# Block sparse attention: values projected for all tokens, and another order in a quad

## The chip, the cores and the metric

The kernel runs on one core of a Trainium2 chip. The metric is the device time of one execution in microseconds (us), as the median of the runs. TensorE (PE) multiplies matrices, VectorE (DVE), ScalarE (ACT) and GpSimd (POOL) work on rows of 128 partitions, SyncE (SP) issues transfers. TensorE writes into eight banks of 128 x 512 values each, from which VectorE and ScalarE read.

## The reference

Four decoder layers run one after the other over 2 batches of 512 tokens of 128 features, each with a self attention, a cross attention and a feed-forward of experts. The change touches one of the twelve stages, the self attention of the second layer. It is block sparse: tokens are taken in 16 blocks of 32, every block of queries picks 3 blocks of keys by the mean scores, and each of 16 heads of 8 features attends to those 96 keys.

```python
Q = heads(x @ W_Q)
K = heads(x @ W_K)
V = heads(x @ W_V)
Qp = Q.reshape(Bx, H, Tr, BM, D).mean(axis=3)
Kp = K.reshape(Bx, H, Tc, BN, D).mean(axis=3)
avg_sc = jnp.einsum('bhid,bhjd->bhij', Qp, Kp).mean(axis=(0, 1))
_, idx = jax.lax.top_k(avg_sc, k)
Ksel = Kb[:, :, idx]
Vsel = Vb[:, :, idx]
logits = jnp.einsum('bhtqd,bhtknd->bhtqkn', Qb, Ksel).reshape(Bx, H, Tr, BM, k * BN) * scale
P = jax.nn.softmax(logits, axis=-1)
Ob = jnp.einsum('bhtqs,bhtsd->bhtqd', P, Vsel.reshape(Bx, H, Tr, k * BN, D))
return O @ W_O
```

Here `x` is the layer-normalised input, and the result is added to the stream.

## The kernel before, in words

Every engine has its own list of instructions in a fixed order, and semaphores join them. Activations are held turned, features on the partitions and tokens along the row. All matrix products go through one helper (line 212), so their rows carry `L212`; transposes carry the line that calls them. A product of 32-bit values shows as two records, a transpose as one.

The stage (class `BlockSparseAttention` on top of `NarrowBlocks`) has three parts.

The **choice**: after the layer norm TensorE projects the queries of all tokens, multiplies the block means, projects the keys of all tokens (`tensor`, into banks 6 and 7), and scores the blocks. VectorE ranks them and writes the token number at which each chosen block starts. VectorE, ScalarE and POOL then each copy one of the three slots (`copy_chosen`, line 1280): 16 copies of 128 x 128 each, with the token number read into a register before each. A copy takes the chosen block of the normalised input and of the keys, for both batches at once. VectorE (two) and POOL (six) also lay the queries out in slots (`lay_queries`).

The **quads**: eight quads of 128 queries each, that is four blocks. For quad n TensorE makes `values(n)` (four products of the 96 chosen inputs with the values' weight, taken by ScalarE), `maxima(n)` (16 score products in four groups of 32 partitions, whose maxima VectorE takes, line 1160), `turn_peaks(n)` (four transposes of the maxima, line 1024, taken by ScalarE, line 1107), `shifted(n)` (the scores the other way round less their maxima, into banks 0 to 3, from which ScalarE takes four exponentials, line 1125), `sums(n)` and `weigh(n)` (the softmax's sums and the weighted values), and `project(n)`. Four heads share a group of 32 partitions, so the weighted values come in four slots, of which each partition needs one.  VectorE inverts the sums (line 1166), multiplies all four slots by them (line 1174), and the output projection sums over the slots with four weights that POOL masked before (line 1207). VectorE adds the result to the stream (line 1180).

The **order in a quad** is written out by hand. TensorE's is `shifted(n)`, `turn_peaks(n + 1)`, `sums(n - 1)`, `weigh(n - 1)`, `values(n + 2)`, `project(n - 2)`, `maxima(n + 2)`; ScalarE's is four exponentials of n, then the peaks of n + 1, then the values of n + 2; VectorE's is `normalise(n - 1)`, `add_projected(n - 2)`, `maxima(n + 2)`. All products but the shifted scores go round a ring of four banks, in the order that `quad_order` lists. A product that comes fifth waits until the first one's bank has been taken (`wait_free`), and `maxima` waits for the banks of all its four groups before the first of them.

Of the kernel before, what the change touches and what calls it, by code (L numbers as in the profile page):

```python
# [20 lines left out]
P = 128  # L21
B, S = 2, 512
N = B * S
# [845 lines left out]
class NarrowBlocks:  # L869
# [25 lines left out]
    def lay_out_core(self, at):  # L895
# [7 lines left out]
        self.rows = c.bent  # L903
        self.wo_slots, at = c.part(at, 4, D), at + 4 * D
# [3 lines left out]
        self.wo_ready = self.counting("k_slots_ready", 4)  # L908
# [3 lines left out]
        self.blocks_by_pool = c.sem("l1a_q_blocks_by_pool")  # L912
        self.shifted_ready = self.counting("shifted_scores_ready", 4 * self.QUADS)
# [13 lines left out]
    def quad_order(self):  # L927
# [15 lines left out]
        yield from project_out(last - 1) + project_out(last)  # L943
# [42 lines left out]
    def tensor_quads(self, pe):  # L986
        c, K = self.c, self.KEYS

        def keys(n):
            self.wait_free(pe, ("keys", n))  # L990
            c.mm(self.ring(("keys", n))[:, 0:4 * K], c.par("l1a", "wk"),
                 self.h_picked[:, n // 4, self.units(n), :, :].rearrange("p i s j -> p (i s j)")).then_inc(
                     self.ring_filled.semaphore, 1)
# [79 lines left out]
        pe.wait_ge(*self.wo_ready.at(4))  # L1073
# [77 lines left out]
    def vector_quads(self, dve):  # L1151
# [12 lines left out]
        def normalise(n):  # L1164
# [3 lines left out]
            self.wait_filled(dve, ("out", n))  # L1168
            if n >= 2:
                self.wait_filled(dve, ("projected", n - 2))  # L1170
            shape = [P, 4, 4, BLOCK]
            inverse = self.inverse[:, n % 2, :].rearrange("p (u q) -> p u q", u=4)
            spread = lambda ap: ap.rearrange("p (u j q) -> p u j q", j=4, q=BLOCK)
            v.tensor_tensor(spread(self.rows[:, n % 2, :]), spread(self.ring(("out", n))[:, :]),
                            inverse.unsqueeze(2).broadcast_to(shape), ALU.mult).then_inc(taken, 1)
# [2245 lines left out]
```

## Time and profile before

| | |
|---|---|
| median of 3 runs | 1423.19 us (1422.72 to 1436.85) |
| the profiled execution | 1427.33 us, span 1424.6 us |
| busy share of the span | PE 91%, DVE 52%, ACT 36%, POOL 17% |
| mean granted clock of TensorE | 0.922 of 2.4 GHz |
| this stage | about 267 us to 370 us; the quads from 293.96 us |

The span is the time from the first to the last instruction of the program in one profiled execution; all times within the trace count from its start. A busy TensorE is not one at its peak, since ends of products are modelled. The granted clock is either 1.00 (2.4 GHz) or 0.50 (1.2 GHz) at a moment; a value between is a mean over a stretch.

### The profile page before, as it was taken

To read this page: it belongs to the slowest core of one execution; us is meant where nothing else is said; L and a number is where in the kernel's file an instruction comes from. 1 tells how busy PE (TensorE), PEld (TensorE's weight loads), DVE (VectorE), ACT (ScalarE), POOL (GpSimd) and SP (SyncE) were. 2 spreads that over 40 slices of the span, in tenths; PEclk is the share of its full clock that TensorE was granted. 3 is DMA by queue.
4 is the path that set the end of the run, shared out by engine and by line. 5 is a ranking of instruction groups with operands and counts; after the bars stand their busy time and mean duration, and the time that the engine had idled before them with its cause. 6 is when DMAs were issued, how large, how long until landed. Compare 5 with 4: busy or idle time off the path is not lost.

```text
span 1424.6 us, 18774 instructions
## 1 busy us (share of the span) xinstructions
PE 1295.8 (91%) x6888; PEld 715.8 (50%) x6908; DVE 736.2 (52%) x2022; ACT 505.9 (36%) x1126; POOL 240.9 (17%) x298
## 2 busy tenths in 40 slices
PE   7999999759999999999899799999998855989999
PEld 4764444347645444466466435445554633546443
DVE  5754333424546333766675545434774697335433
ACT  3453222233245122165165155234355221023233
POOL 0224000120103000000000103898233021000000
PEclk9999999969889999999999789999899857887999
DMA  7000110100000100100000000110300010000010
GB/s 273 1 1 23 45 45 0 48 1 3 2 1 0 47 32 0 45 2 2 0 2 1 0 1 1 44 30 1 119 1 1 2 35 18 0 0 1 29 45 15
DMA packets 8266, 32.65 MB, mean 23 GB/s; under 512 B 1296, under 2 KB 2416, under 8 KB 7536
## 3 DMA queue, kind: packets, MB, share of 16 engines
q1 hardware_dynamic: 8176, 31.46, 6.2%
q8 instruction: 55, 0.90, 0.3%
q14 instruction: 35, 0.29, 0.1%
HBM read 30.67 MB, written 0.52 MB: 22 GB/s over the span
## 4 chain that ended last, share of the span: by engine, by line
PE 83%; DVE 7%; issue 6%; ACT 2%; POOL 1%; DVEq 0%; DMA 0%; POOLq 0%; SPq 0%; ACTq 0%
PE bank L212 76%; PE bank L548 3%; DVE arena L1160 1%; PE bank L1704 1%; PE bank L575 1%; POOL arena L3060 1%; PE bank L731 0%; POOL probs L3064 0%; PE bank L1024 0%; DVE arena L1849 0%; DVEq L1279 0%; PE bank L2040 0%; DMA early_params<-in_params_l0a 0%; DVE arena L324 0%; ACT hidden L2158 0%
## 5 line engine op out<-in xcount | busy, mean ns | idle before, releaser
L2617 DVE TENSOR_TENSOR arena<-arena,bank 128x512 f32<-128x512 f32 (+1 forms) x240 | 160.6, 686 | 286.5 <-PE bank L212 168.0
L212 PE MATMUL bank<-arena 128*32 128x16 f32 (+14 forms) x1972 | 255.2, 422 | 50.6 <-ACT probs L3003 14.3
L212 PE MATMUL bank<-h,expert_weights 128*128 128x512 f32 (+1 forms) x536 | 264.5, 598 | 0.0
L212 PE MATMUL bank<-arena,expert_weights 128*128 128x512 f32 (+1 forms) x480 | 237.8, 593 | 0.8
L212 PEld LDWEIGHTS bank<-arena 32*128 32x128 f32 (+5 forms) x1972 | 147.2, 194 | 117.7 <-issue 30.6
L212 PEld LDWEIGHTS bank<-h,expert_weights 128*128 128x128 f32 (+1 forms) x536 | 101.0, 190 | 125.3 <-issue 122.3
L212 PEld LDWEIGHTS bank<-arena,expert_weights 128*128 128x128 f32 (+1 forms) x480 | 91.0, 190 | 109.3 <-issue 95.2
L2506 ACT ACTIVATE arena<-bank 128x512 f32<-128x512 f32 (+1 forms) x112 | 66.9, 597 | 198.1 <-PE bank L212 198.1
L212 PE MATMUL bank<-scaled_h,expert_weights 128*128 128x512 f32 x168 | 85.8, 592 | 0.0
L2506 ACT ACTIVATE arena<-bank,params_l3f 128x512 f32<-128x512 f32 x64 | 44.0, 687 | 71.0 <-PE bank L212 71.0
L2506 ACT ACTIVATE arena<-bank,params_l2f 128x512 f32<-128x512 f32 x64 | 43.5, 687 | 66.1 <-PE bank L212 66.0
L2242 DVE CUSTOM_DVE_ANT_0 arena<-bank,arena 128x128 f32<-128x128 f32 (+3 forms) x128 | 56.6, 488 | 19.5 <-PE bank L212 19.1
L290 ACT ACTIVATE ln_squares<-bank 128x512 f32<-128x512 f32 (+1 forms) x32 | 18.2, 574 | 131.4 <-PE bank L212 131.4
L605 ACT ACTIVATE probs<-probs,peaks 128x128 f32<-128x128 f32 (+2 forms) x64 | 35.3, 551 | 79.4 <-DVE peaks L644 79.4
L622 POOL COPY arena<-l2a_recips 128x512 f32<-128x512 f32 x16 | 9.9, 616 | 299.2 <-DVE l2a_recips L653 299.2
L212 PE MATMUL bank<-arena,early_params 128*128 128x128 f32 (+3 forms) x186 | 52.8, 447 | 7.6 <-DVE arena L662 3.1
L2523 POOL TENSOR_TENSOR arena<-arena 128x512 f32<-128x512 f32 (+1 forms) x28 | 36.1, 1296 | 100.4 <-ACT arena L2512 100.4
L212 PEld LDWEIGHTS bank<-scaled_h,expert_weights 128*128 128x128 f32 x168 | 31.2, 186 | 40.9 <-issue 39.9
L212 PEld LDWEIGHTS bank<-arena,early_params 128*128 128x128 f32 (+1 forms) x186 | 34.3, 220 | 23.3 <-issue 14.6
L212 PE MATMUL bank<-h,early_params 128*128 128x512 f32 x96 | 44.3, 611 | 1.6 <-DVE x L675 0.8
L212 PE MATMUL bank<-consts,ln_rstd 128*128 128x128 f32 (+1 forms) x244 | 41.5, 339 | 2.6 <-DVE ln_rstd L311 1.6
L605 ACT ACTIVATE hidden<-hidden,peaks 128x128 f32<-128x128 f32 (+2 forms) x64 | 35.3, 552 | 19.8 <-DVE peaks L644 19.8
(340 smaller groups left out, 1823.1 us busy)
## 6 DMA issues: line engine op xcount, KB each, us to landing
expert_weights<-in_l0f_experts SPq DMA_DIRECT2D x8, 768.0 KB, 4.3
expert_weights<-in_l1f_experts SPq DMA_DIRECT2D x8, 544.0 KB, 3.8
expert_weights<-in_l2f_experts SPq DMA_DIRECT2D x8, 512.0 KB, 3.5
early_params<-in_dft SPq DMA_DIRECT2D x2, 2048.0 KB, 10.6
expert_weights<-in_l3f_experts SPq DMA_DIRECT2D x8, 512.0 KB, 3.5
early_params<-in_params_l2a SPq DMA_DIRECT2D x1, 2061.5 KB, 11.1
params_l3x<-in_params_l3x SPq DMA_DIRECT2D x1, 1288.5 KB, 13.9
early_params<-in_params_l0x SPq DMA_DIRECT2D x1, 1024.5 KB, 7.8
```

The costliest lines, as they stand in the source:

```text
L212: return self.nc.tensor.matmul(out, lhsT, rhs, start=start, stop=stop, skip_group_check=True)
L290: c.nc.scalar.activation(self.squares[0:r, i * k:(i + 1) * k], c.bank[i][0:r, 0:k], ACT.Square).then_inc(self.squares_ready, 1)
L548: last = c.nc.tensor.transpose(c.bank[3 + side][:, i * P:(i + 1) * P], self.probs(2 * k + side)[:, i * P:(i + 1) * P], c.const("ident"))
L575: last = c.nc.tensor.transpose(c.bank[7][:, qt * P:(qt + 1) * P], self.expanded[:, qt * P:(qt + 1) * P], c.const("ident"))
L605: last = c.nc.scalar.activation(values, values, ACT.Exp, bias=c.peaks[:, peak:peak + 1], scale=-1.0, accum_out=c.totals[:, total:total + 1])
L1160: v.tensor_reduce(self.peaks[:, n % 2, at:at + 3 * (P + 1) + 1:P + 1], self.ring(key)[:, 0:4 * K].rearrange("p (u k) -> p u k", u=4), AX.X ...
L1704: last = c.nc.tensor.transpose(self.ring(("turn", n))[:, t * P:(t + 1) * P], self.peaks[:, b, t, j * P:(j + 1) * P], c.const("ident"))
L2242: last = v.tensor_tensor_reduce(self.scratch[:, self.places[key] % 4, at:at + width], self.ring(key)[:, at:at + width], self.mask[:, S - w ...
L2506: c.nc.scalar.activation(self.slot(k), c.bank[2 + k % self.banks][0:w, :], func, bias=bias, scale=1.0).then_inc(self.bent_ready, 1)
L2523: self.c.nc.gpsimd.tensor_tensor(self.slot(k), self.slot(k), self.linear[0:w, k % 3, :], ALU.mult).then_inc(self.product_ready, 1)
L2617: v.tensor_tensor(self.slot(k), self.slot(k), other, ALU.mult).then_inc(self.hidden_ready, 1)
L3060: self.taps.pool_then(pool, v.tensor_scalar(self.work[:, t % 2, :], self.work[:, t % 2, :], 0.9 * TAKEN, None, ALU.is_lt))
```

## The change

The values are projected for all tokens, as the keys are: two more products, one for each batch, stand behind the key products (banks 4 and 5, free once the queries are taken), ScalarE copies the results beside the keys, and `copy_chosen` copies chosen blocks of values and keys rather than of inputs and keys. In a quad, `values(n)` transposes the copied values, where it multiplied. VectorE picks each partition's slot out of the four (four operations with the slot masks, the first a product, then three that multiply and add), and multiplies by the inverted sums; the output projection is one product with the plain weight, and POOL masks no weights. The bank of the weighted values is free after the fourth operation. The normalised input is written to the shared tile `h` instead of the arena. The order in a quad is another, and the projection comes one quad later.

```diff
         for n in range(self.QUADS):
             yield from project("keys", n + 2)
+            yield from project("values", n + 2)
+            yield from project_out(n - 3) if n >= 3 else []
+            yield from maxima(n + 2) if n + 2 < self.QUADS else []
             yield from [(("turn", n + 1), "scalar")] if n + 1 < self.QUADS else []
             yield from [(("sums", n - 1), "vector"), (("out", n - 1), "vector")] if n else []
-            yield from project("values", n + 2)
-            yield from project_out(n - 2) if n >= 2 else []
-            yield from maxima(n + 2) if n + 2 < self.QUADS else []
...
-                last = c.mm(self.ring(("values", n))[0:K, u * D:(u + 1) * D],
-                            self.h_picked[:, n // 4, 4 * (n % 4) + u, :, :].rearrange("p s j -> p (s j)"),
-                            c.par("l1a", "wv"))
+                last = c.nc.tensor.transpose(self.ring(("values", n))[0:K, u * D:(u + 1) * D],
+                                             self.v_turned[:, n // 4, 4 * (n % 4) + u, :, :].rearrange("p s j -> p (s j)"),
+                                             c.const("ident"))
...
         def project(n):
-            self.wait_taken(pe, ("out", n))
             self.wait_free(pe, ("projected", n))
-            rows = self.rows[:, n % 2, :].rearrange("p (u j q) -> p u j q", j=4, q=BLOCK)
-            for j in range(4):
-                last = c.mm(self.ring(("projected", n))[:, 0:P], self.wo_slots[:, j, :], rows[:, :, j, :],
-                            start=(j == 0), stop=(j == 3))
-            last.then_inc(self.ring_filled.semaphore, 1)
+            pe.wait_ge(*self.rows_ready.at(n + 1))
+            c.mm(self.ring(("projected", n))[:, 0:P], c.par("l1a", "wo"),
+                 self.rows[:, n % 2, :]).then_inc(self.ring_filled.semaphore, 1)
...
             shifted(n)
             if n + 2 < self.QUADS and "keys" in self.projects:
                 keys(n + 2)
+            if n + 2 < self.QUADS:
+                values(n + 2)
+            if n >= 3:
+                project(n - 3)
+            if n + 2 < self.QUADS:
+                maxima(n + 2)
             if n + 1 < self.QUADS:
                 turn_peaks(n + 1)
             if n:
                 sums(n - 1)
                 weigh(n - 1)
-            if n + 2 < self.QUADS:
-                values(n + 2)
-            if n >= 2:
-                project(n - 2)
-            if n + 2 < self.QUADS:
-                maxima(n + 2)
         sums(self.QUADS - 1)
         weigh(self.QUADS - 1)
+        project(self.QUADS - 3)
         project(self.QUADS - 2)
         project(self.QUADS - 1)
...
             exponentials(n)
             if n + 2 < self.QUADS:
                 take_keys(n + 2)
+            if n + 2 < self.QUADS:
+                take_values(n + 2)
             if n + 1 < self.QUADS:
                 take_turned(n + 1)
-            if n + 2 < self.QUADS:
-                take_values(n + 2)
...
+            c.dve_then(dve, v.tensor_scalar(kept[0], out[:, 0, :, :], slots[:, 0:1], None, ALU.mult))
+            for j in range(1, 3):
+                c.dve_then(dve, v.scalar_tensor_tensor(kept[j], out[:, j, :, :], slots[:, j:j + 1], kept[j - 1],
+                                                       ALU.mult, ALU.add))
+            v.scalar_tensor_tensor(kept[3], out[:, 3, :, :], slots[:, 3:4], kept[2], ALU.mult,
+                                   ALU.add).then_inc(taken, 1)
+            self.wait_taken(dve, ("out", n))
             if n >= 2:
                 self.wait_filled(dve, ("projected", n - 2))
-            shape = [P, 4, 4, BLOCK]
...
-            v.tensor_tensor(spread(self.rows[:, n % 2, :]), spread(self.ring(("out", n))[:, :]),
-                            inverse.unsqueeze(2).broadcast_to(shape), ALU.mult).then_inc(taken, 1)
+            v.tensor_tensor(self.rows[:, n % 2, :], self.kept[:, 3, :], self.inverse[:, n % 2, :],
+                            ALU.mult).then_inc(self.rows_ready.semaphore, 1)
...
         for n in range(self.QUADS):
+            if n >= 3:
+                add_projected(n - 3)
+            if n + 2 < self.QUADS:
+                maxima(n + 2)
             if n:
                 normalise(n - 1)
-            if n >= 2:
-                add_projected(n - 2)
-            if n + 2 < self.QUADS:
-                maxima(n + 2)
         normalise(self.QUADS - 1)
+        add_projected(self.QUADS - 3)
         add_projected(self.QUADS - 2)
         add_projected(self.QUADS - 1)
...
-        for j in range(4):
-            v.tensor_scalar(self.wo_slots[:, j, :], c.par("l1a", "wo"), c.const("slots")[:, j:j + 1], None,
-                            ALU.mult).then_inc(self.wo_ready.semaphore, 1)
...
         for b in range(B):
-            c.mm(c.bank[6 + b][:, :], c.par("l1a", "wk"), self.h[:, b * S:(b + 1) * S]).then_inc(self.k_ready, 1)
+            c.mm(c.bank[6 + b][:, :], c.par("l1a", "wk"), self.h[:, b * S:(b + 1) * S]).then_inc(self.vk_ready, 1)
+        for b in range(B):
+            pe.wait_ge(*self.q_taken.at(b + 1))
+            c.mm(c.bank[4 + b][:, :], c.par("l1a", "wv"), self.h[:, b * S:(b + 1) * S]).then_inc(self.vk_ready, 1)
         pe.wait_ge(self.choice_step, 2)
...
-        for b in range(B):
-            act.wait_ge(self.k_ready, b + 1)
-            c.nc.scalar.copy(self.k[:, b * S:(b + 1) * S], c.bank[6 + b][:, :]).then_inc(self.k_taken, 1)
+        for i in range(2 * B):
+            act.wait_ge(self.vk_ready, i + 1)
+            at = i % B * S
+            c.nc.scalar.copy(self.vk[:, 1 - i // B, at:at + S],
+                             c.bank[6 + i if i < B else 2 + i][:, :]).then_inc(self.vk_taken, 1)
```

## Rows read from the trace of the kernel before

**Rows 1.** Busy time by stretch: length, then PE, PEld, DVE, ACT, POOL, clock, transfers.

```profile
293.90:306.70 12.80, 9.18 (x84) 7.72 (x85) 3.90 (x8) 1.78 (x4) 4.83 (x5) 0.50 0.01 2
313.50:370.00 56.50, 52.16 (x1115) 42.10 (x1116) 27.21 (x48) 21.61 (x41) 0.49 (x1) 1.00 0.01 3
```

**Rows 2.** Chain of waits, 265 to 372 us, a quad's two longest pieces: start, length, what.

```profile
338.45 1.95 DVE arena L1160 x4
...
341.10 3.84 PE bank L212 x80
```

**Rows 3.** Timeline of the choice: start, length, engine, line, operation, out<-in, idle before.

```profile
275.12 1.96 PE L212 MATMUL bank<-arena,early_params 128*128 128x512 f32 x4
275.32 0.23 DVE L1300 COPY l1a_means<-bank 128x64 f32<-128x64 f32 x1 [0.72 <-PE bank L212]
...
277.01 0.27 PE L212 MATMUL bank<-l1a_means 128*16 128x16 f32 x4
...
280.92 0.20 DVE L1315 CAST totals<-bank 1x48 uint32<-1x48 f32 x1 [0.50 <-PE bank L212]
```

**Rows 4.** Timeline of the first quads: values products and transposes of peaks.

```profile
293.96 1.99 PE L212 MATMUL bank<-early_params,arena 128*96 128x128 f32 x8 [13.08 <-DVE arena L1280]
...
304.94 1.09 PE L1024 MATMUL bank<-consts,arena 128*128 128x128 f32 x4 [0.69 <-DVE arena L1160]
```

**Rows 5.** Timeline of one quad at the full clock, until the next quad's score products.

```profile
337.30 2.02 PE L212 MATMUL bank<-arena 32*128 32x96 f32 x64 [0.47 <-DVE x L1180]
...
340.17 2.05 ACT L1125 ACTIVATE probs<-bank 96x512 f32<-96x512 f32 x4 [3.62 <-PE bank L212]
...
340.44 0.66 PE L1024 MATMUL bank<-consts,arena 128*128 128x128 f32 x4 [0.26 <-DVE arena L1160]
...
341.03 1.95 PE L212 MATMUL bank<-hidden,arena 96*32 96x128 f32 x64
342.09 0.60 ACT L1107 COPY arena<-bank 128x512 f32<-128x512 f32 x1
...
342.91 1.12 PE L212 MATMUL bank<-early_params,arena 128*96 128x128 f32 x8
343.17 0.69 DVE L1174 TENSOR_TENSOR bent<-bank,arena 128x512 f32<-128x512 f32 x1
...
343.86 1.06 PE L212 MATMUL bank<-bent,arena 128*128 128x128 f32 x8
344.06 0.58 ACT L1107 COPY arena<-bank 96x512 f32<-96x512 f32 x1 [1.37 <-PE bank L212]
344.96 0.29 DVE L1180 TENSOR_TENSOR x<-x,bank 128x128 f32<-128x128 f32 x1 [1.10 <-PE bank L212]
...
345.39 2.02 PE L212 MATMUL bank<-arena 32*128 32x96 f32 x64 [0.47 <-DVE x L1180]
```

**Rows 6.** One line's instructions, the maxima: duration in ns, lowest, median, highest.

```profile
L1160 DVE TENSOR_REDUCE arena<-bank x32: 547/550/561, 298.8 to 356.0; 128x4 f32<-128x384 f32 x32
```

**Rows 7.** Timeline: marks of the exponentials, the last shifted scores, the last addition.

```profile
310.46 2.05 ACT L1125 ACTIVATE probs<-bank 96x512 f32<-96x512 f32 x4 [2.51 <-PE bank L212]
...
356.36 2.05 ACT L1125 ACTIVATE probs<-bank 96x512 f32<-96x512 f32 x4 [3.62 <-PE bank L212]
...
360.19 1.13 PE L212 MATMUL bank<-arena 32*96 32x128 f32 x32
...
362.19 2.05 ACT L1125 ACTIVATE hidden<-bank 96x512 f32<-96x512 f32 x4 [3.31 <-PE bank L212]
...
369.16 0.29 DVE L1180 TENSOR_TENSOR x<-x,bank 128x128 f32<-128x128 f32 x1 [0.71 <-PE bank L212]
```

**Rows 8.** Busy time and clock by stretch, columns as in rows 1.

```profile
310.50:313.50 3.00, 1.41 (x12) 1.20 (x12) 0.00 (x0) 2.98 (x6) 0.00 (x0) 1.00 0.00 0
...
396.00:399.00 3.00, 2.43 (x17) 1.51 (x18) 2.60 (x7) 1.44 (x3) 0.00 (x0) 1.00 0.00 0
399.50:402.50 3.00, 2.44 (x16) 1.30 (x9) 1.13 (x4) 2.04 (x4) 0.00 (x0) 0.50 0.00 0
```

More of the change, by code:

```diff
@@ L902, in lay_out_core @@
         self.inverse, at = c.part(at, 2, P), at + 256
-        self.rows = c.bent
-        self.wo_slots, at = c.part(at, 4, D), at + 4 * D
+        self.kept, at = c.part(at, 4, P), at + 4 * P
+        self.rows = c.bent[:, :, 0:P]
         self.slot_ones, at = c.part(at, 160), at + 160
@@ L907, in lay_out_core @@
         self.filled = self.counting("constants_filled", 3)
-        self.wo_ready = self.counting("k_slots_ready", 4)
         self.q_ready = self.counting("q_projected", 2)
@@ L912, in lay_out_core @@
         self.blocks_by_pool = c.sem("l1a_q_blocks_by_pool")
+        self.rows_ready = self.counting("weighted", self.QUADS)
         self.shifted_ready = self.counting("shifted_scores_ready", 4 * self.QUADS)
@@ L935, in quad_order @@
             yield from project("keys", n + 2)
+            yield from project("values", n + 2)
+            yield from project_out(n - 3) if n >= 3 else []
+            yield from maxima(n + 2) if n + 2 < self.QUADS else []
             yield from [(("turn", n + 1), "scalar")] if n + 1 < self.QUADS else []
             yield from [(("sums", n - 1), "vector"), (("out", n - 1), "vector")] if n else []
-            yield from project("values", n + 2)
-            yield from project_out(n - 2) if n >= 2 else []
-            yield from maxima(n + 2) if n + 2 < self.QUADS else []
         last = self.QUADS - 1
         yield from [(("sums", last), "vector"), (("out", last), "vector")]
-        yield from project_out(last - 1) + project_out(last)
+        yield from project_out(last - 2) + project_out(last - 1) + project_out(last)
     def ring(self, key):
@@ L991, in keys @@
             c.mm(self.ring(("keys", n))[:, 0:4 * K], c.par("l1a", "wk"),
-                 self.h_picked[:, n // 4, self.units(n), :, :].rearrange("p i s j -> p (i s j)")).then_inc(
+                 self.v_turned[:, n // 4, self.units(n), :, :].rearrange("p i s j -> p (i s j)")).then_inc(
                      self.ring_filled.semaphore, 1)
@@ L1063, in project @@
         def project(n):
-            self.wait_taken(pe, ("out", n))
             self.wait_free(pe, ("projected", n))
-            rows = self.rows[:, n % 2, :].rearrange("p (u j q) -> p u j q", j=4, q=BLOCK)
-            for j in range(4):
-                last = c.mm(self.ring(("projected", n))[:, 0:P], self.wo_slots[:, j, :], rows[:, :, j, :],
-                            start=(j == 0), stop=(j == 3))
-            last.then_inc(self.ring_filled.semaphore, 1)
+            pe.wait_ge(*self.rows_ready.at(n + 1))
+            c.mm(self.ring(("projected", n))[:, 0:P], c.par("l1a", "wo"),
+                 self.rows[:, n % 2, :]).then_inc(self.ring_filled.semaphore, 1)
         pe.wait_ge(*self.filled.at(3))
-        pe.wait_ge(*self.wo_ready.at(4))
         if "keys" in self.projects:
@@ L1168, in normalise @@
             self.wait_filled(dve, ("out", n))
+            out = self.ring(("out", n))[:, :].rearrange("p (u j q) -> p j u q", j=4, q=BLOCK)
+            kept = [self.kept[:, j, :].rearrange("p (u q) -> p u q", u=4) for j in range(4)]
+            slots = c.const("slots")
+            c.dve_then(dve, v.tensor_scalar(kept[0], out[:, 0, :, :], slots[:, 0:1], None, ALU.mult))
[5 more added lines that the diff above has]
+            self.wait_taken(dve, ("out", n))
             if n >= 2:
                 self.wait_filled(dve, ("projected", n - 2))
-            shape = [P, 4, 4, BLOCK]
-            inverse = self.inverse[:, n % 2, :].rearrange("p (u q) -> p u q", u=4)
-            spread = lambda ap: ap.rearrange("p (u j q) -> p u j q", j=4, q=BLOCK)
-            v.tensor_tensor(spread(self.rows[:, n % 2, :]), spread(self.ring(("out", n))[:, :]),
-                            inverse.unsqueeze(2).broadcast_to(shape), ALU.mult).then_inc(taken, 1)
+            v.tensor_tensor(self.rows[:, n % 2, :], self.kept[:, 3, :], self.inverse[:, n % 2, :],
+                            ALU.mult).then_inc(self.rows_ready.semaphore, 1)
         def add_projected(n):
@@ L1204, in fill @@
         v.memset(self.peaks, 0.0).then_inc(self.filled.semaphore, 1)
-        pool.wait_ge(c.loaded["l1a"], 16)
-        for j in range(4):
-            v.tensor_scalar(self.wo_slots[:, j, :], c.par("l1a", "wo"), c.const("slots")[:, j:j + 1], None,
-                            ALU.mult).then_inc(self.wo_ready.semaphore, 1)
 class BlockSparseAttention(NarrowBlocks):
@@ L1218, in __init__ @@
         self.c, self.ln, self.index = c, ln, index
-        self.h, self.k, self.q = [c.part(i * N, N) for i in range(3)]
-        self.hk = c.part(0, 2 * B, S)
+        self.h = c.h
+        self.vk, self.q = c.part(0, 2, N), c.part(2 * N, N)
+        self.of_tokens = c.part(0, 2 * B, S)
         self.norm = ln.use(c.x, self.h, (c.x_ready, 2 * index + 2))
         self.picked = c.part(3 * N, 2 * B, NBLK, TOPB * BLOCK).rearrange("p m i (s j) -> p m i s j", s=TOPB)
-        self.h_picked, self.k_picked = self.picked[:, 0:B, :, :, :], self.picked[:, B:2 * B, :, :, :]
+        self.v_turned, self.k_picked = self.picked[:, 0:B, :, :, :], self.picked[:, B:2 * B, :, :, :]
         self.lay_out_core(3 * N + 2 * B * NBLK * self.KEYS)
-        self.k_ready = c.sem("l1a_k_projected")
-        self.k_taken = c.sem("l1a_k_taken")
+        self.vk_ready = c.sem("l1a_values_keys_projected")
+        self.vk_taken = c.sem("l1a_values_keys_taken")
         self.choice_product = c.sem("l1a_choice_product")
@@ L1267, in tensor @@
         pe.wait_ge(*self.q_taken.at(B))
-        pe.wait_ge(self.k_taken, B)
+        pe.wait_ge(self.vk_taken, 2 * B)
         for semaphore in self.picked_by.values():
@@ L1275, in copy_chosen @@
         engine.wait_ge(self.choice_step, 4)
-        engine.wait_ge(self.k_taken, B)
+        engine.wait_ge(self.vk_taken, 2 * B)
         for i in range(NBLK):
@@ L1279, in copy_chosen @@
             token = engine.value_load(self.token_words[0:1, at:at + 1], min_val=0, max_val=S - BLOCK)
-            copy(self.picked[:, :, i, slot, :], self.hk[:, :, bass.ds(token, BLOCK)]).then_inc(done, 1)
+            copy(self.picked[:, :, i, slot, :], self.of_tokens[:, :, bass.ds(token, BLOCK)]).then_inc(done, 1)
     def scalar(self, act):
```

## The prediction

> **What bounds the kernel now.** I read the stretches first: from 313.5 us to 370 us the quads of this attention run with TensorE busy for 52.2 of 56.5 us at the full granted clock (1.00, that is 2.4 GHz), while VectorE is busy 27.2 us and ScalarE 21.6 us; the stretch before it, 293.9 to 306.7 us, runs at 0.50 (1.2 GHz) [rows 1]. Then the chain of waits: a quad's chain goes through the maxima (1.95 us on VectorE), the transpose of the peaks, and 3.84 us of TensorE in one piece: sums, weighing, values and output projection [rows 2]. So this loop is a chain of TensorE work with small waits, and two of the pieces that the change shrinks, values and projection, lie on it. The timeline of one quad gives the pieces, from the score products at 337.30 to the next ones at 345.39, a period of 8.09 us [rows 5]: scores of quad n+2 and shifted scores of n+1 until the exponentials start (340.17); 0.27 until the peaks' transposes (340.44); 0.59 of transposes; 1.88 for sums and weighing (341.03 to 342.91); 0.95 for values; 1.06 for the projection (343.86, 1.06), then 0.47 of waiting for VectorE's addition.
>
> **The choice of blocks.** Two products of 512 columns over all tokens are added behind the key products on TensorE, and the product that scores the blocks stands behind them in the same queue. The block means are ready at 275.32 + 0.23 = 275.55, but that product starts at 277.01, when the two key products, begun at 275.12, are through [rows 3]: it waits for TensorE already, so two more products of this kind move it by 1.89 at most (277.01 - 275.12) and by about 1.7 without their pipeline's end. All behind it is one chain: ranks, token numbers (until 280.92 + 0.20), copies on three engines, first values product at 293.96, released by VectorE's last copy [rows 4]. I take +1.7; below that nothing hides it. ScalarE's two extra copies, 0.6 us each as the ones of 128 x 512 in rows 5, end near 279.4 (278.7 and one copy), before the token numbers, so they cost nothing; without that cover they would cost 1.2. The copies themselves keep shape and count. No DMA is added or moved. POOL loses four products of a weight with the slot masks, ahead of its copies, hidden under the choice: 0.
>
> **Values by transposes.** Four values products are eight records and took 1.99 us at the low clock [rows 4]; four transposes of the peaks are four records and took 1.09 there. The first two quads' values stand on the chain (values, ScalarE's copy, scores), each at the low clock, so -0.9 twice, -1.8. In a quad at the full clock it is 0.95 against 0.59, -0.36. Bounds: no gain, if a transpose of 96 columns to a different tile behaves as a product, and -1.8. I take -1.8, as the rows of the transposes are the nearest.
>
> **The projection and VectorE.** One product instead of four: 1.06 becomes 0.27 (a quarter), -0.79 in a quad. VectorE does five operations of 128 columns, at 0.29 each by its addition of 128 columns out of a bank: 1.45, and with their waits on each other I take 1.5, against 0.69 now [rows 5], +0.8. Bounds for each new operation: 0.2 and 0.35. They start when weighing ends and lie beside the next shifted scores (2.0 us) and the gap found below; VectorE has 29 of 56 us free [rows 1]. So 0 in a quad; +0.8 without that cover.
>
> **The order in a quad: a new wait.** This decides. After: shifted(n), values(n+2), projection(n-3), scores(n+2), transposes of peaks(n+1), sums and weighing(n-1). The banks form a ring of four, and the last of the four score products reuses the bank of values(n+2), or waits for its copy before all four. ScalarE does the copy in order behind the four exponentials of n. Let the exponentials start at time 0. TensorE does transposes and projection until about 0.9. ScalarE's next copy starts 1.92 later (340.17 to 342.09) and takes 0.58 [rows 5]; a product follows its releaser by 0.14 (345.25 to 345.39). Scores can start at 2.64, so TensorE stands idle some 1.75. Then VectorE's first maximum starts 1.15 after the scores' start and takes 0.55 [rows 2, 6]; the transposes reuse that bank, so they start at 2.64 + 1.15 + 0.55 + 0.04 = 4.38; now the same maxima are hidden behind the shifted scores. Then 0.59, 1.88 and the shifted scores alone, 1.99 (360.19 to the exponentials at 362.19) [rows 7]: the period is 8.84, against 8.09. TensorE has 1.15 us less to do and waits 1.9 more.
>
> **The sum**, by the marks of the exponentials [rows 7]. First mark (310.46): +1.7 - 1.8 = -0.1. From it to the seventh quad's (356.36) it takes 45.90 now. After: the first quad has no sums, but its shifted scores wait for the copy of the peaks: 4.38 + 0.66 + 0.03 + 0.60 + 0.05 + 1.99 = 7.7; five more at 8.84 are 44.2; together 51.9, +6.0. From there to the last mark (362.19) 5.83 now; after, projection 0.27, transposes 0.59, sums and weighing 1.88, shifted 1.99, 4.8: -1.0. From there to the end of the last addition (369.45) it is 7.26; after, VectorE's five operations and three additions in a row end it at 7.3: 0. Sum at a clock that stays: -0.1 + 6.0 - 1.0 = **+4.9**.
>
> **The clock.** The loop now has idle stretches of 1.75 and 0.6 in each quad, and half of what replaces them is transposes. Rows bound this from both sides [rows 8]: from 310.5 to 313.5 TensorE was busy 1.41 of 3 us and the clock stayed at 1.00; from 396 to 399, in the attention behind, built alike (scores, a wait for maxima, transposes, shifted scores), it was busy 2.43 of 3 and was at 0.50 right after, with 2.44 of 3. One stayed, the other fell; the rows do not decide which of them this loop will be like. The price of a fall: transposes, sums, weighing and shifted scores, 4.46 us at full clock, take twice that at worst, +4.5, and with the scores (2.87 to the exponentials less 1.99) +5.3 (transposes of peaks 1.09 against 0.66 [rows 4, 5] are a little better); I take half, 2.65, for a clock that comes back on the way, and nothing for a quad without a fall. Between no fall and all six quads I take three: +8.0. The Trainium skill, "TensorE: Matmul & The Clock Gate", section "A second HAM failure mode: psum-queue depth-cycling", tells of a kernel that cycled through PSUM banks and idled briefly between groups of products, and whose clock went up and down; by it the sum would be near the six falls, +20.8. The fall after 399 agrees, the stay after 310.5 does not.
>
> **Forecast**: +4.9 + 8.0 = +12.9. The profiled execution has a span of 1424.6 and its own time of 1427.33, 4.1 above the median of 1423.19; it would become 1440, and the median **1436**.
>
> **Rivals.**
> (a) The gaps come but the clock stays up: 1423.2 + 4.9 = 1428. For it: the whole present stretch at 1.00 and the stay from 310.5 on.
> (b) The clock stays low through all quads: 5.3 in each of six quads and some 4 in the last two, +36 in all with +4.9 about +41: 1464. Against it: it came up near 310 in the first quad's shifted scores, which the change leaves as they are, and stayed [rows 1, 8]. The Trainium skill, same page, section "Part 4: PE-mode transpose", says that the full clock does not engage for transposes; by that rule this case gains, as four products per quad become transposes. The rows agree only so far as the low stretch held transposes too [rows 4].
> (c) Other side: the low clock behind this stage. The next attention is at 0.50 from 399.5 on [rows 8]; if it is met with the clock up, some 20 us of TensorE work there lose their half-speed share, up to -10. It decides from where that gain passes the +4.9 of the gaps: 1418. For it: its clock moves between the levels already; against it: nothing in the change touches its work.
> (d) The transposes are no cheaper than the products: the first two quads lose their -1.8, the later ones hide it in the gap: 1430.
>
> **Chances.** Forecast 0.47, (a) 0.30, (b) 0.08, (c) 0.08, (d) 0.07. One per cent is 14 us, about what a measurement of this kernel can tell from no change. Slower by more: half of the forecast's cases (four falls or more) and (b), some in the others: 0.34. Faster by more would need -14, more than (c) gives: 0.03. Within: 0.63. The range leaves out (b), most of (c) and five or six falls; it reaches from (a) less 2 for unknown costs, 1426, to five falls, 1423.2 + 4.9 + 13.3 = 1441, with VectorE's operations uncovered in some quads 1445.
>
> **What would show it.** Right: the score products of a quad released by ScalarE's copy, 1.7 us after the projection; the peaks' transposes released by the first maximum; a period of 8.8 or, where the granted clock is 0.50, 10 to 13; the block scoring at about 278.7. Wrong: a period under 8.1, a copy ahead of the exponentials, the first mark later than 311, or a clock of 1.00 throughout.

## The result, and the profile after

The changed kernel takes **1445.16 us** (median of 20 runs, 1434.32 to 1455.53) against 1422.14 of the kernel before in the same comparison (20 runs): a ratio of **1.0159, 95% interval 1.0143 to 1.0175**, 23.0 us slower. The forecast was +12.9. The time lies 0.2 us beyond the upper end of the range, 1445, and "slower by over 1%", which happened, had a chance of 0.34 against 0.63 for "within 1%".

The profiled execution has a span of 1445.6 us, 21.0 above that of before. (Every trace here is of one execution; a time is the median of the runs given with it.) I measured it by the forecast's own marks, the first exponential of each quad, and by the end of the stage ahead (267.79 before, 272.55 after) and VectorE's last addition (369.45 and 395.27). From the one to the other the stage takes 101.66 us before and 122.72 after, +21.06: the whole difference. (The parts ahead of and behind it are 4.8 longer and 4.8 shorter, with the same code in both, and cancel. Over all the traces of this case the stage ahead ends between 267.5 and 272.7, so a difference of this size comes without the change too.)

Busy time by stretch, from mark to mark, then to the stage's end, of the kernel after (columns as in rows 1: length, PE, PEld, DVE, ACT and POOL busy, granted clock, transfers):

```profile
315.06:324.91 9.85, 6.81 (x81) 4.30 (x82) 1.95 (x4) 3.11 (x6) 0.00 (x0) 0.67 0.01 2
324.91:337.85 12.94, 10.58 (x145) 8.23 (x146) 4.61 (x10) 3.12 (x7) 0.00 (x0) 0.54 0.01 1
337.85:349.51 11.66, 8.84 (x145) 6.89 (x146) 4.55 (x10) 3.10 (x6) 0.00 (x0) 0.71 0.01 1
349.51:361.70 12.19, 9.49 (x147) 7.48 (x148) 4.94 (x12) 3.11 (x6) 0.00 (x0) 0.72 0.00 1
361.70:370.77 9.07, 6.37 (x147) 4.92 (x148) 4.80 (x11) 3.11 (x6) 0.00 (x0) 1.00 0.01 2
370.77:382.64 11.87, 9.22 (x147) 7.14 (x147) 4.98 (x12) 3.11 (x7) 0.00 (x0) 0.71 0.01 3
382.64:395.27 12.63, 10.35 (x247) 8.25 (x248) 9.13 (x23) 6.06 (x11) 0.00 (x0) 0.98 0.01 2
```

The same from the kernel before, its first, second and fifth period:

```profile
310.46:316.49 6.03, 4.33 (x84) 3.29 (x84) 1.74 (x4) 3.02 (x7) 0.00 (x0) 1.00 0.01 3
316.49:323.98 7.49, 6.47 (x150) 5.06 (x148) 3.60 (x7) 3.11 (x7) 0.00 (x0) 1.00 0.01 2
340.17:348.27 8.10, 7.37 (x158) 5.98 (x156) 3.90 (x8) 3.12 (x7) 0.00 (x0) 1.00 0.01 4
```

Read the lengths beside the clock. Before, the first period was 6.03 us, the second 7.49, and the others to the seventh mark 8.09 or 8.10, all at 1.00. Now only the fifth quad is at 1.00, and it takes 9.07; the five others are at 0.54 to 0.72 and take 9.85 to 12.94. The clock falls four times in them, since the first fall lasts from the first quad into the second, here a stretch of the kernel after:

```profile
320.00:336.50 16.50, 13.47 (x175) 9.95 (x177) 5.02 (x11) 3.69 (x7) 0.00 (x0) 0.50 0.01 2
```

So there are two losses: a longer chain, and a clock that falls again and again.

The timeline of the kernel after shows the chain (start, length, engine, line, operation, out<-in, and in brackets the idle time before and what ended it): the choice of blocks, the first values, the one quad at the full clock, and the last projection.

```profile
279.87 3.68 PE L212 MATMUL bank<-h,early_params 128*128 128x512 f32 x8
...
283.48 0.27 PE L212 MATMUL bank<-l1a_means 128*16 128x16 f32 x4
...
283.79 0.16 DVE L1309 COPY l1a_block_scores<-bank 16x16 f32<-16x16 f32 x1 [3.48 <-PE bank L212]
...
300.43 1.06 PE L998 MATMUL bank<-consts,arena 128*96 128x128 f32 x4 [13.07 <-DVE arena L1285]
...
361.70 2.05 ACT L1122 ACTIVATE probs<-bank 96x512 f32<-96x512 f32 x4 [5.86 <-PE bank L212]
362.08 0.39 PE L212 MATMUL bank<-bent,early_params 128*128 128x128 f32 x2
...
363.62 0.60 ACT L1104 COPY arena<-bank 96x512 f32<-96x512 f32 x1
364.48 1.15 PE L212 MATMUL bank<-arena 32*128 32x96 f32 x32 [2.01 <-ACT arena L1104]
...
366.32 0.63 PE L1024 MATMUL bank<-consts,arena 128*128 128x128 f32 x4 [0.69 <-DVE arena L1157]
366.88 1.96 PE L212 MATMUL bank<-hidden,arena 96*32 96x128 f32 x64
...
369.02 0.35 DVE L1169 TENSOR_SCALAR arena<-bank,consts 128x128 f32<-128x128 f32 x1
...
394.48 0.46 PE L212 MATMUL bank<-bent,early_params 128*128 128x128 f32 x2 [2.28 <-DVE bent L1178]
```

In a quad, the score products (364.48) wait 2.01 us for ScalarE's copy of the values (363.62), which stands behind four exponentials that began at 361.70. The peaks' transposes (366.32) wait another 0.69 for the first maximum. In the kernel before the same places held waits of 0.47 and 0.26 [rows 5]. The first values take 1.06 us, against 1.99 [rows 4]. The block scores (283.48) start when the four wide products, begun at 279.87, are through, 3.61 us behind their start, against 1.89 [rows 3].

The chain of waits of the kernel after says the same (start, length, what; answers to rows 2):

```profile
361.72 2.03 ACT probs L1122 x4
363.75 0.48 ACT arena L1104
...
364.48 1.15 PE bank L212 x32
365.64 0.55 DVE arena L1157
...
366.95 3.84 PE bank L212 x104
```

ScalarE's exponentials and its copy are on the chain now, 2.5 us in each of the six quads; before, a quad's chain held TensorE, VectorE's maxima [rows 2] and its addition of 0.30 us, and nothing of ScalarE.

### The profile page after: what moved, and what is told of

The parts are those of the page before. It is cut to its first block, busy times and chain, and to the rows that moved or that the text cites. A ratio compares the mean times of both kernels' runs of the same rounds, so it can differ in the third digit from the quotient of the medians.

```text
span 1445.6 us, 18658 instructions
## 1 busy us (share of the span) xinstructions
PE 1305.5 (90%) x6812; PEld 718.6 (50%) x6832; DVE 743.7 (51%) x2054; ACT 506.2 (35%) x1128; POOL 238.6 (17%) x294
## 4 chain that ended last, share of the span: by engine, by line
PE 82%; issue 7%; DVE 6%; ACT 2%; POOL 1%; DVEq 0%; DMA 0%; POOLq 0%; SPq 0%; ACTq 0%
PE bank L212 76%; PE bank L548 3%; PE bank L1711 1%; PE bank L575 1%; POOL arena L3067 1%; PE bank L1024 1%; PE bank L731 0%; ACT hidden L1122 0%; ACT probs L1122 0%; POOL probs L3071 0%; ACT arena L1104 0%; DMA early_params<-in_params_l0a 0%; DVE arena L1856 0%; DVEq L1284 0%; PE bank L2047 0%
## 5 line engine op out<-in xcount | busy, mean ns | idle before, releaser
L212 PE MATMUL bank<-arena 128*32 128x16 f32 (+14 forms) x1972 | 258.9, 431 | 59.3 <-ACT arena L1104 14.4
L212 PEld LDWEIGHTS bank<-arena 32*128 32x128 f32 (+5 forms) x1972 | 150.3, 203 | 128.5 <-issue 39.2
L290 ACT ACTIVATE ln_squares<-bank 128x512 f32<-128x512 f32 (+1 forms) x32 | 18.2, 573 | 134.4 <-PE bank L212 134.4
L212 PE MATMUL bank<-arena,early_params 128*128 128x256 f32 (+3 forms) x178 | 47.0, 426 | 7.6 <-DVE arena L662 3.1
L212 PE MATMUL bank<-h,early_params 128*128 128x512 f32 x108 | 51.6, 628 | 0.8 <-DVE x L675 0.8
L212 PE MATMUL bank<-x,consts 128*128 128x512 f32 x48 | 33.1, 808 | 13.5 <-DMA early_params<-in_params_l0a 6.6
```

Of the source, the lines that this page charges most:

```text
L212: return self.nc.tensor.matmul(out, lhsT, rhs, start=start, stop=stop, skip_group_check=True)
L290: c.nc.scalar.activation(self.squares[0:r, i * k:(i + 1) * k], c.bank[i][0:r, 0:k], ACT.Square).then_inc(self.squares_ready, 1)
```

## The experiments

The theory to test: the order in the quad makes the wait, and the wait makes the clock fall; the two together are the loss. Rivals: VectorE's five operations, the values by transposes (as transposes, or as work taken from TensorE), and the choice of blocks.

**The order back.** The change without its new order; shown is the list of the ring, and the lists of TensorE, ScalarE and VectorE go back likewise:

```diff
             yield from project("keys", n + 2)
+            yield from [(("turn", n + 1), "scalar")] if n + 1 < self.QUADS else []
+            yield from [(("sums", n - 1), "vector"), (("out", n - 1), "vector")] if n else []
             yield from project("values", n + 2)
-            yield from project_out(n - 3) if n >= 3 else []
+            yield from project_out(n - 2) if n >= 2 else []
             yield from maxima(n + 2) if n + 2 < self.QUADS else []
-            yield from [(("turn", n + 1), "scalar")] if n + 1 < self.QUADS else []
-            yield from [(("sums", n - 1), "vector"), (("out", n - 1), "vector")] if n else []
...
```

> The changed kernel with the order in a quad of before, on TensorE, ScalarE and VectorE and in the ring (the projection two quads later again); values by transposes, one projection and VectorE's five operations stay. Theory (the order makes the gap, and the gap makes the clock fall): ScalarE's copy of the values is off the path again, the period is 7.6 us (8.09 less 0.36 less 0.79, with some 0.7 given back as the scores wait for VectorE's longer chain), the granted clock stays at 1.00 or falls once, and the time is 1415 to 1425. Rival A (transposes instead of products let the clock fall whatever the order): the low clock stays in most quads, 1435 or more. Rival B (VectorE's five operations cost): the scores wait for them, a period of 8.5 or more at full clock, 1428 or more.

Measured: 1424.3 (12 runs) against 1423.0, ratio 1.0025 (1.0 to 1.005). The loss is gone with the order, to within 0.5%, though the transposes and the five operations stayed. But the period is 8.05, not 7.6, although TensorE has less to do than before. The timeline of this kernel shows the place:

```profile
328.13 0.39 PE L212 MATMUL bank<-bent,early_params 128*128 128x128 f32 x2
...
329.67 0.28 DVE L1183 TENSOR_TENSOR x<-x,bank 128x128 f32<-128x128 f32 x1
330.09 2.02 PE L212 MATMUL bank<-arena 32*128 32x96 f32 x64 [1.57 <-DVE x L1183]
```

The score products wait 1.57 us for VectorE's addition, which stands behind its five operations (327.91 to 329.74); before, that wait was 0.47 [rows 5]. So the rival on VectorE is partly true in this order: what values and projection save goes into that wait. In the changed order, the wait for ScalarE's copy covers it. Among the six quads the clock fell once, in the fifth (9.71 us, mean clock 0.82).

**The order alone**, in the kernel before:

> The kernel before with nothing but the new order in a quad on all engines (values by four products, four projection products, VectorE's one operation of before). Theory: the same wait for ScalarE's copy, a period near 9.0, but TensorE works 2.0 us of the 2.7 us ahead of the scores, so the clock falls seldom: 1426 to 1433, slower than before and faster than the changed kernel, though it does more work. Rival B (what the change put into the quads costs, not the order): 1420 to 1424. Rival D (the order alone costs all of it, clock included): 1440 or more.

Measured: 1441.17 (6 runs) against 1423.0, ratio 1.013 (1.01 to 1.0159). The theory missed, and its rival D came: the order alone makes most of the loss, 18.2 of 23.0 us, falls included. Busy time by stretch, mark to mark, of this kernel (columns as above):

```profile
314.19:324.22 10.03, 7.41 (x85) 5.13 (x85) 1.95 (x4) 3.11 (x6) 0.00 (x0) 0.67 0.01 2
324.22:336.34 12.12, 10.28 (x149) 8.15 (x150) 3.60 (x6) 3.11 (x7) 0.00 (x0) 0.68 0.00 1
336.34:345.30 8.96, 6.62 (x149) 5.14 (x150) 3.60 (x6) 3.11 (x7) 0.00 (x0) 1.00 0.01 2
345.30:354.37 9.07, 7.51 (x157) 6.07 (x158) 3.89 (x7) 3.11 (x7) 0.00 (x0) 1.00 0.01 2
354.37:365.05 10.68, 9.13 (x157) 7.30 (x158) 3.89 (x7) 3.11 (x6) 0.00 (x0) 0.84 0.01 3
```

The first three quads have no projection to put in the gap, so TensorE idles for the copy (1.25, 1.15 and 1.65 us), and two of them lose the clock. From the fourth on the four projections fill part of it (0.86 us of idling stay); one of those three loses it. I had counted on that filling for all quads.

**The gap filled.** In the changed kernel, two wide products (512 columns) whose results are not used run in the gap:

```diff
                 self.wait_free(pe, ("scores", n, g))
+                if n >= 2 and g == 0:
+                    for _ in range(2):
+                        c.mm(self.ring(("scores", n, 0))[:, :], c.par("l1a", "wo"), self.h[:, 0:S])
```

> The changed kernel with two extra products of 512 columns (about 1.7 us at full clock) in the gap ahead of the score products of quads 2 to 7, into the bank that the first score product overwrites; their results are not used. Theory: the chain is as long as before (ScalarE's copy), but TensorE works in the gap, so the clock stays at 1.00; period 9.0 to 9.2, time about 1422 + 6 = 1428 (1425 to 1432), in spite of more work. Rival A (the time went into the chain itself, the low clock only follows): 1443 or more. Rival C (the low clock comes from transposes): 1438 or more.

Measured: 1429.02 (12 runs), ratio 1.0067 (1.0033 to 1.0101). The timeline and the busy time by stretch of this kernel:

```profile
340.46 1.88 PE L212 MATMUL bank<-h,early_params 128*128 128x512 f32 x4
...
341.77 0.60 ACT L1107 COPY arena<-bank 96x512 f32<-96x512 f32 x1
342.47 1.15 PE L212 MATMUL bank<-arena 32*128 32x96 f32 x32
```

```profile
313.98:321.93 7.95, 6.55 (x85) 4.11 (x86) 1.95 (x4) 3.11 (x7) 0.00 (x0) 0.93 0.01 2
321.93:330.88 8.95, 7.86 (x149) 5.30 (x150) 4.51 (x10) 3.10 (x6) 0.00 (x0) 1.00 0.01 2
...
357.67:366.58 8.91, 8.09 (x150) 5.67 (x150) 4.89 (x12) 3.11 (x6) 0.00 (x0) 1.00 0.01 2
```

The scores still wait for the same copy, 2.6 us behind the exponentials' start, but TensorE has work until then (0.40 us of idling is left in the second and third quad, none in the next three), and after the clock came up in the first quad it stayed at 1.00. This is the step that separates the two losses: with more work on TensorE the stage takes 108.05 us, **+6.4 over before for the longer chain**, and the **14.7** up to 122.72 are the falls. The trace is of an execution of 1429.06. Five of the twelve runs took 1434 to 1445, and no trace shows why; the ratio, which counts them, stands for +9.5 us, the medians differ by 6.0.

**The gap filled with transposes.** The same, with twelve transposes of 128 columns in the place of the two products.

> The changed kernel with twelve extra transposes of 128 columns (about 1.8 us at full clock) in the gap ahead of the score products of quads 2 to 7, where the kernel with the gap filled had two products of 512 columns; their results are not used. Theory 1 (a gap filled with any work of TensorE keeps the clock up): as there, 1429, no stay at 0.50 after the first quad. Theory 2 (the Trainium skill's sentence that the full clock does not engage for transposes holds for keeping it, too): the clock falls in most quads as in the changed kernel, 1440 to 1448.

Measured: 1432.68 (12 runs) against 1423.36, ratio 1.0066 (1.0034 to 1.0098), the same ratio as with products; the traced execution took 1427.17, 5.5 under the median. The timeline of one quad of this kernel, and two stretches:

```profile
348.54 1.47 PE L1015 MATMUL bank<-consts,h 128*128 128x128 f32 x12
...
350.55 1.15 PE L212 MATMUL bank<-arena 32*128 32x96 f32 x32 [0.54 <-issue]
```

```profile
328.43:339.01 10.58, 9.08 (x157) 7.40 (x158) 4.67 (x11) 3.11 (x7) 0.00 (x0) 0.84 0.01 2
339.01:347.92 8.91, 7.68 (x159) 6.18 (x160) 4.83 (x12) 3.11 (x6) 0.00 (x0) 1.00 0.01 2
```

One fall in six quads, where the changed kernel has four low stretches over five quads. (One more quad took 9.79 us at 1.00, with a pause of 0.62 on TensorE that the profile puts down to no wait.) Transposes in the gap hold the clock up nearly as products do in these traces. They leave 0.34 to 0.81 us of it idle; whether the one fall comes from that or from their being transposes is not shown. The Trainium skill, "TensorE: Matmul & The Clock Gate", section "Part 4: PE-mode transpose", says that the full clock does not engage for transposes; the trace does not bear that out here: by it this kernel should have stayed near 1445.

**The copies moved to VectorE.** In the changed kernel, VectorE copies the values out of the bank, so that they don't stand behind the exponentials.

```diff
-        project = lambda what, n: [((what, n), "scalar")] if ...
+        project = lambda what, n: [((what, n), "vector" if what == "values" else "scalar")] if ...
...
+        def take_values(n):
+            self.wait_filled(dve, ("values", n))
+            v.tensor_copy(self.v_picked[0:K, n, :, :].rearrange("p u d -> p (u d)"),
+                          self.ring(("values", n))[0:K, 0:4 * D]).then_inc(taken, 1)
...
```

> The changed kernel, its order kept, but the copy of a quad's values goes to VectorE, ahead of its addition and maxima, so that it does not stand behind ScalarE's four exponentials. Theory: the scores start about 1.45 us after the exponentials' start instead of 2.8, the period at full clock falls from 9.07 to about 7.7, the clock falls seldom, and the time is 1415 to 1428. Rival A (transposes): the clock stays low in most quads, a period of 10 or more, 1438 or more. Rival B (VectorE is the bound): with 0.6 us more in a quad on VectorE the time is above the changed kernel's 1445.

Measured: 1429.54 (11 runs) against 1423.0, ratio 1.0047 (1.0027 to 1.0067). The timeline of one quad of this kernel:

```profile
335.86 2.05 ACT L1119 ACTIVATE hidden<-bank 96x512 f32<-96x512 f32 x4 [3.20 <-PE bank L212]
...
336.45 0.69 DVE L1156 COPY arena<-bank 96x512 f32<-96x512 f32 x1 [0.50 <-PE bank L998]
...
337.48 1.15 PE L212 MATMUL bank<-arena 32*128 32x96 f32 x32 [0.84 <-DVE x L1182]
```

The copy starts 0.59 behind the exponentials instead of 1.92, the wait is 0.84 instead of 2.01, and the period at the full clock 7.71 instead of 9.07, as expected: it is the place behind the exponentials that makes the gap. The clock still fell in three of the six quads, where the forecast said seldom, and the time lies 1.5 us above its 1415 to 1428: even the shorter waits, 0.84 here and 0.69 for the first maximum, are not safe.

**The block scores first.** The changed kernel with the product that scores the blocks ahead of the two value products (one run):

> The changed kernel with the block-scoring product moved ahead of the two value products (still behind the key products). Theory: the first mark of the exponentials comes 1.7 us earlier, 40.8 us after the stage before ends instead of 42.52; the quads are as in the changed kernel, 1440 to 1447. Rival (the value products are hidden): 42.5.

Measured: 1443.57, and the first mark stands 40.39 us behind the end of the stage before, against 42.52 in the changed kernel: -2.13. The timeline of this kernel:

```profile
281.90 0.26 PE L212 MATMUL bank<-l1a_means 128*16 128x16 f32 x4
...
282.20 0.16 DVE L1309 COPY l1a_block_scores<-bank 16x16 f32<-16x16 f32 x1 [1.77 <-PE bank L212]
...
311.46 1.59 PE L212 MATMUL bank<-arena,consts 32*96 32x512 f32 x8
```

VectorE's wait for the scores is 1.77 instead of 3.48, 1.71 less, as the forecast priced it. Of the other 0.4, 0.34 belong to the clock: the last products ahead of the mark took 1.59 us instead of 1.93 (at 313.12 in the changed kernel), as the granted clock rose from 0.50 to 1.00 while they ran, and in the changed kernel only behind the mark, at about 316.2. The quads were as in the changed kernel (65.78 us from the first to the seventh mark, five of six below the full clock).

**The parts that gain.** Values by transposes from the projected tokens, but the order, the four projections and the one VectorE operation of before; the block scores ahead of the key and value products, and the last value product behind the product that spreads the chosen token numbers:

> The order in a quad of before, VectorE's one operation and the four projection products of before; kept of the change are the values projected for all tokens and transposed in a quad. The block-scoring product goes ahead of the key and value products, and the last value product goes behind the product that spreads the token numbers. Theory: the first mark of the exponentials comes 39.5 us after the stage before ends (42.67 before: less 1.8 for transposes, less 1.4 for the block scores), the period is 7.7 us (8.09 less 0.36), the clock stays up, the stage takes 96 to 97 us instead of 101.7, and the time is 1415 to 1420. Rival (transposes in place of products let the clock fall, whatever fills the rest): 1425 or more.

Measured: 1418.68 (12 runs) against 1423.36, ratio 0.998 (0.9942 to 1.0018), not to be told from no change by the runs; but the stage took 97.44 us in the profile, 4.2 less than before, with a period of 7.62 and no fall in the quads. So the rival that transposes in place of products let the clock fall is out for this order. The first mark came at 40.82, not 39.5. The timeline of this kernel shows why:

```profile
279.17 0.20 DVE L1322 CAST totals<-bank 1x48 uint32<-1x48 f32 x1 [0.42 <-PE bank L212]
...
280.23 0.59 ACT L1294 COPY arena<-bank 128x512 f32<-128x512 f32 x1 [1.23 <-PE bank L212]
281.73 0.30 ACT L1285 COPY arena<-arena 128x128 f32 x1 [0.92 <-ACT arena L1294]
```

The tokens were there at 279.37, but ScalarE's copy of the last value product ended at 280.82, and the block copies wait for it. So the last value product goes ahead of that product:

```diff
+        pe.wait_ge(*self.q_taken.at(2))
+        c.mm(c.bank[5][:, :], c.par("l1a", "wv"), self.h[:, S:2 * S]).then_inc(self.vk_ready, 1)
         pe.wait_ge(*self.filled.at(3))
         pe.wait_ge(self.choice_step, 3)
         self.choose_product([(small[0:1, 128:128 + NBLK * TOPB], ...
-        pe.wait_ge(*self.q_taken.at(2))
-        c.mm(c.bank[5][:, :], c.par("l1a", "wv"), self.h[:, S:2 * S]).then_inc(self.vk_ready, 1)
```

> The version with the order, the single VectorE operation and the four projections of before, values by transposes, and the block scoring ahead of the key and value products; here the second value product stands ahead of the product that spreads the chosen tokens, not behind it. In the run that had it behind, ScalarE's copy of that product ended at 280.82 while the tokens were there at 279.37, and the block copies began at 281.73. Theory: that copy held the choice up; now it ends near 279.7, the copies begin between 280.6 (VectorE still lays out the queries until then) and 281, the first exponential comes 0.6 to 1.1 us earlier than there, 39.7 to 40.2 us behind the end of the stage before, and the stage takes 96.4 to 96.9 us, against 101.66 in the kernel before: about 1417.5 to 1418.5 with a median of 1423 for before, ratio 0.996 to 0.997. Rival: the copies wait for VectorE's layout of the queries or for the token registers anyway; the first exponential stays at 40.8 and the ratio at 0.997 to 0.998.

Measured: **1417.3 (12 runs) against 1422.73, ratio 0.9959 (0.9932 to 0.9987)**, 0.4% faster than the kernel before. The first mark stands at 39.87, as expected. The stage took 97.81, not 96.9, and the busy time by stretch of this kernel shows the reason:

```profile
311.05:318.73 7.68, 5.56 (x81) 4.49 (x82) 1.95 (x4) 3.01 (x7) 0.00 (x0) 0.78 0.01 2
318.73:361.73 43.00, 39.03 (x874) 30.80 (x876) 21.11 (x37) 18.07 (x35) 0.00 (x0) 1.00 0.01 3
```

The clock fell once in the first quad of that execution (7.68 us against 6.03), and stayed at 1.00 behind it. That execution took 1423.53, the second longest of the twelve.

## Why the prediction was right, and where it was wrong

By the terms of its sum, predicted and then measured in the profiled executions:

| term | predicted | measured |
|---|---|---|
| first mark (choice +1.7, values -1.8) | -0.1 | -0.15 |
| first to seventh mark, clock that stays | +6.0 | +6.7 (gap filled: 52.61 less 45.90) |
| falls of the clock | +8.0 | +15.0 (67.57 less 52.61) |
| seventh to last mark | -1.0 | -1.2 (4.65 less 5.84) |
| tail | 0 | +0.7 (7.98 less 7.26) |
| sum | +12.9 | +21.1 |

The split of the second and third row rests on the kernel with the gap filled; by the changed kernel's own quad at the full clock (five of 9.07, and the forecast's 7.7 for the first) it is +7.2 and +14.5.

**The order makes a wait**: right in place, and 0.23 us a quad short in size. It said that the scores would be released by ScalarE's copy, 1.75 behind the projection, and the transposes by the first maximum; the trace has 2.01 and 0.69, and a period of 9.07 at the full clock for 8.84. Of the 0.23, 0.14 lie between the exponentials' start and the scores' (2.78 for 2.64) and 0.10 between scores and transposes (1.84 for 1.74); the rest agrees to 0.01.

**The clock falls**: the mechanism was right, and this is the step that failed in size. The term was three falls of 2.65 each. In the trace five of six quads are below the full clock, and against the 9.07 of the quad at full clock (7.7 for the first) they lose 2.15, 3.87, 2.59, 3.12 and 2.80, 2.9 each: 14.5 to 15.0 us where the sum has 8.0. The price of a low quad was near; the number, three, had been chosen as the middle of none and six because the rows did not decide it, and that choice is what failed. Counted as falls there are four, and the first costs two quads, which the price of a clock that comes back on the way left out. That the time still came within 0.2 us of the range is in part luck: the upper end, 1445, was five falls at 2.65 plus VectorE's operations uncovered in some quads, and these cost nothing there. The Trainium skill's page "TensorE: Matmul & The Clock Gate", section "A second HAM failure mode: psum-queue depth-cycling", by which the forecast gave a sum of +20.8, was nearer than the middle taken: the trace agrees with it, with a clock that goes down and comes back through five of six quads. That the measured sum, +21.1, is so close to +20.8 is chance: the forecast's figure was six falls at 2.65 on +4.9, the measured one is 15.0 on 6.1.

**Values by transposes**: right in the first quads, 1.99 to 1.06 us each, so rival (d) is out. **Block scores**: +1.7, as measured by VectorE's wait. The forecast's marks for them, 278.7 and a first mark not later than 311, hold when they are counted from the end of the stage ahead, which came 4.76 us later in this trace: 283.48 less 4.76 is 278.72, and 315.06 less 4.76 is 310.30.

**VectorE's five operations**: priced at 1.5, they take 1.85 (four of 0.35 and one of 0.29, with their gaps, 369.02 to 370.86); 0.35 was the upper bound given for one operation. In the quads they cost nothing, as forecast, for the cover named. In the tail there is no cover: the last projection (394.48) waits 2.28 us for the end of that chain, which the last two quads go through one after the other, and the tail is 0.7 longer, twice the 0.35 that the price was short. The run with the old order shows the price in the quads without the cover: a period of 8.05, against 7.62 with the single operation, although its projection is the shorter one (0.39 against 1.06).

**The other rivals.** (a), a clock that stays, did not come; the run with the gap filled is what it would have looked like: its stage is +6.4 and its median +6.0 (+9.5 by the ratio), for the +4.9 given. (b), a clock low through all quads, is out: it came back each time. (c), a gain in the next stage, is out. The timelines of before and after show that attention's first addition to x:

```profile
424.72 0.69 DVE L1884 TENSOR_TENSOR x<-x,arena 128x512 f32<-128x512 f32 x1
```

```profile
451.25 0.69 DVE L1891 TENSOR_TENSOR x<-x,arena 128x512 f32<-128x512 f32 x1
```

It ends 55.96 us behind the stage's end before (425.41 less 369.45), and 56.68 after (451.94 less 395.27).

**What stays open**: why one quad keeps the clock and its neighbour with the same work does not. The fifth quad of the changed kernel was busy 6.37 of 9.07 us at 1.00, and the clock fell in the next. Nor do the runs show how long a wait costs the clock: with a wait of 1.4 to 1.6 us ahead of the scores (the order back) the clock fell in one quad of six, with two waits of 0.84 and 0.69 (the copies moved) in three.

## What to carry to other kernels

A change that takes work off the busy engine can lose by the place where it leaves that engine waiting: ask which queue the next product's releaser stands in, and what is ahead of it there (here a copy behind four exponentials), before counting what the engine saves. A wait of 1 to 2 us in each pass of a loop costs more than its length where the clock falls for it, as it did here; test it by filling the wait with work that isn't needed, since that separates the chain from the clock in one run. And take a bundle of edits apart: here the transposed values, with the block scores moved ahead, gained 0.4% by themselves, and the new order in the same bundle cost 1.3%.

## What the runs showed of the hardware

Transposes in a gap held the granted clock nearly as well as products, in one trace of each: one fall in six quads with twelve transposes, none with two wide products once the clock had come up, and a low clock in five quads of six with the gap of 1.7 to 2.1 us left idle.

An operation of VectorE that reads 128 columns in four strided groups out of a bank and multiplies by a slot's mask took 0.35 us (350 to 352 ns), against 0.29 for the plain addition of 128 columns out of a bank.
